# Late merges in two PSUM banks, late products in four, and a fold moved behind a block's update, in a two-layer graph network

## The chip, the core and the metric

The kernel runs on one core of a Trainium2 chip. The metric is the device time of one execution in microseconds (us). Times in the trace count from the start of the profiled execution's span.

## The reference

Two graph layers over N = 6250 nodes with D = 96 features and E = 200000 edges (sorted by destination):

```python
h = jnp.maximum(_layernorm(x), 0.0)
hid = relu(edge_attr @ W1.T + b1)
msg = (hid @ W2.T + b2) * h[src]
x = x + relu(h @ Ws.T + bs + segment_sum(msg, dst) @ Wn.T + bn)
h = jnp.maximum(_layernorm(x), 0.0)
x = x + segment_sum(h[src] @ W + b, dst) / clip(deg, 1, None)
```

The second layer is linear in h, so the kernel doesn't gather for it. It counts, during the first layer, how many edges lead from each source node to each destination, and later multiplies these counts with h.

## The kernel before, in words

**Main loop.** The edges are worked in 196 groups of 1024. GpSimd gathers the source rows of each group (L781), TensorE forms edge weights and sums per destination, VectorE and ScalarE build one-hot matrices and copy counts from PSUM to SBUF. The groups fall into 34 turns; a turn covers a window of at most 256 destination columns and keeps its counts as a matrix of 49 source tiles x 128 sources x 256 columns in f16. Counts are stored to `counts_dram` and loaded again when needed. The new features of the source nodes come in eight blocks (`ORDER` 7 to 0); of each, VectorE and ScalarE make three bf16 parts that add up to the f32 value (`parts1_rows`, 291 columns: three times 96 features and a one). As soon as a block is there, parts of the second layer are done in the main loop (64 early events).

**The late phase**, which the change touches, begins when the last group is summed. It has 35 late turns (`LATE`, here numbered 0 to 34), each a turn's counts over a stretch of source tiles: turn 0 has 46 tiles, turn 1 three, turns 2 to 5 seven, 6 to 11 three, 12 and 13 fourteen, 14 to 18 seven, 19 to 23 three, 24 to 27 fourteen, 28 to 31 seven, 32 to 34 three. Each late turn goes through:

- `late_apply` (L1121), TensorE: for each of the two halves m of the 256 columns one product per tile (L1049, 128 x 128 counts times 128 x 291 parts) into one PSUM bank. The bank comes from `banks` (L351), a ring of five: `apply_ps`, the two halves of `hid_ps`, and the two `count_ps`. It waits for the counts' load (`counts_in`), for block 0's update where the stretch begins at tile 0 (`dve_up`), and for the fold that frees the bank (L1128).
- `fold` (L1447), VectorE: adds the three parts, PSUM to SBUF (L1449), one per half.
- `select_nodes` (L1452), VectorE: two one-hot matrices that place the columns in the window (L1454).
- `merge` (L1067), TensorE: three matmul lines (L1075 to L1077, five to six instructions) into `merge_ps` (L350), one PSUM region of `agg_ps`. It waits for the select, both folds, and the add of the merge before (`merge_added`, L1072).
- `merge_add` (L1458), VectorE: loads the window's base into a register (L1459, on VectorE's sequencer) and adds the region to `acc[1]` in SBUF (L1463).
- At late turns 9, 13, 18, 23, 27, 32 and at the end, `last_products` (L1140, L1148) on TensorE, and one turn later `output` (L1640; L1645, L1647, L1651, L1654) on VectorE, finish a block of 7 tiles.

**Order.** The order on each engine is written out by hand. TensorE runs (L1151) for each turn r: products of r, then merge of r-1, then last products if due. VectorE runs (L1657) for each r: both folds of r, select of r, wait for the merge of r-1, its add, then the output if due. Ahead of that loop VectorE has the end of block 0's update mixed with turn 0's folds: `centers`, `variances`, fold of the first half, `normals` (L1521, L1523), fold of the second half, select, `rests` (L1528), `thirds` (L1532). Of that update ScalarE does L904, L908, L912 (needs `normals`) and L916 (needs `rests`). SP loads the counts of a turn into one of eight slots (L585) once the products of the turn eight before have ended.

Of the kernel before, what the change touches and what calls it, by code (L numbers as in the profile page):

```python
# [9 lines left out]
ALU = mybir.AluOpType  # L10
# [3 lines left out]
P = 128  # L14
# [9 lines left out]
D1 = D + 1  # L24
# [191 lines left out]
def gnn_program(nc, x, src_ids, src_cols, dst_ids, dst_flat, edge_flat, w1b, w2t, b2, wst, bs, wnt, bn, w, b, out):  # L216
# [12 lines left out]
    with ExitStack() as ctx:  # L229
# [118 lines left out]
        iota_ps = w_ps[:, 0:3, D:P]  # L348
        some_ps = agg_ps[:, W:W + MID * D].rearrange("p (q d) -> p q d", d=D)
        merge_ps = agg_ps[0:D1, W:W + CW]  # L350
        banks = [apply_ps[:, 0:R * D1], *[hid_ps[:, u * HALF:u * HALF + R * D1] for u in range(2)], *[t[:, 0:R * D1] for t in count_ps]]  # L351

        def hot_start(v, tile):
            return ((v % HOT_UNITS) * UT + tile) * (ROW + LOWS)
# [620 lines left out]
        def _(pe):  # L975
# [70 lines left out]
            def apply(job, bank, counts, tiles, m):  # L1046
                lo, hi = tiles
                for tile in range(lo, hi):
                    last = nc.tensor.matmul(bank, counts[:, tile - lo, m * P:(m + 1) * P], parts1_rows[:, tile, 0:R * D1],  # L1049
                                            start=(tile == lo), stop=(tile == hi - 1))  # L1050
                last.then_inc(applied, 1)
# [12 lines left out]
                    pe.wait_ge(folded, job)  # L1064
                apply(job, banks[0], counts, (e.lo, e.hi), m)

            def merge(event, u):  # L1067

                pe.wait_ge(selected, event + 1)
                pe.wait_ge(folded, 2 * event + 2)  # L1070
                if event > 0:
                    pe.wait_ge(merge_added, event)  # L1072

                common = NEAR[1][0]
                nc.tensor.matmul(merge_ps[:, common:CW], folds[u][:, 1, :], select[u][:, SPAN[1]], start=True, stop=False)  # L1075
                nc.tensor.matmul(merge_ps[:, common:P], folds[u][:, 0, :], select[u][:, common:P], start=False, stop=True)
                nc.tensor.matmul(merge_ps[:, 0:common], folds[u][:, 0, :], select[u][:, 0:common], start=True, stop=True).then_inc(merged, 1)  # L1077

            pe.wait_ge(w1_rows_in, 32)
            hidden(0)  # L1080
# [40 lines left out]
            def late_apply(r, m):  # L1121
                t, lo, hi = LATE[r]
                job = JOBS + CHUNKS * r + m
                if r > 0 and m == 0:
                    pe.wait_ge(counts_in[(r - 1) % RING], 16 * ((r - 1) // RING + 1))
                if lo == 0:
                    pe.wait_ge(dve_up, UPDATES * DVE_STEPS)
                pe.wait_ge(folded, max(JOBS, job - len(banks) + 1))  # L1128
                if r == 0:
                    pe.wait_ge(relu_done, GROUPS)  # L1130
                    pe.wait_ge(count_copied, FILL0[GROUPS])
                counts = ring[(r - 1) % RING] if r > 0 else stages[t % 2][:, lo:hi, :]
                apply(job, banks[(2 * r + m) % len(banks)], counts, (lo, hi), m)

            pe.wait_ge(added, GROUPS)
            update_products(w_ps, ORDER[-1], 0, SIZES[0]).then_inc(products_done, 1)
# [14 lines left out]
            for r in range(len(LATE)):  # L1151
                late_apply(r, 0)
                late_apply(r, 1)
                if r > 0:
                    merge(len(EVENTS) + r - 1, 1 + (r - 1) % 2)
                for n, k in enumerate(OUT_ORDER):
                    if r == OUTPUT[k]:
                        pe.wait_ge(merge_added, len(EVENTS) + WHOLE[k] + 1)
                        last_products(n, k)
            merge(len(EVENTS) + len(LATE) - 1, 1 + (len(LATE) - 1) % 2)  # L1160
            for n, k in enumerate(OUT_ORDER):
                if OUTPUT[k] == len(LATE):
                    pe.wait_ge(merge_added, len(EVENTS) + WHOLE[k] + 1)
# [55 lines left out]
        def _(dve):  # L1219
# [235 lines left out]
                                                   column_node[:, t * CHUNKS + m:t * CHUNKS + m + 1], None, ALU.is_equal)  # L1455
                last.then_inc(selected, 1)

            def merge_add(event, t):  # L1458
                base = dve.value_load(turn_base[0:1, t:t + 1], min_val=0, max_val=FRONT + NPAD)  # L1459
                if event > 0:  # L1460
                    dve.wait_ge(merge_added, event)
                to = acc[1][:, bass.ds(base, CW)]
                nc.vector.tensor_tensor(to, to, merge_ps, ALU.add).then_inc(merge_added, 1)  # L1463

            def hot_rows(v):
                c, unit = divmod(v, U)
# [164 lines left out]
            n = UPDATES - 1  # L1631
            centers(n)
            variances(n)
            fold(JOBS, 1, banks[0])
            normals(n)
            fold(JOBS + 1, 1, banks[1])
            select_nodes(len(EVENTS), LATE[0][0], 1)
            rests(n, k)
            thirds(n, k)
            def output(n, k):  # L1640

                o, done = (xb, rb)[n % 2], 4 * n
# [14 lines left out]
            for r in range(len(LATE)):  # L1657
                event, u = len(EVENTS) + r, 1 + r % 2
                if r > 0:
                    fold(2 * event, u, banks[2 * r % len(banks)])  # L1660
                    fold(2 * event + 1, u, banks[(2 * r + 1) % len(banks)])
                    select_nodes(event, LATE[r][0], u)
                    dve.wait_ge(merged, event)
                    merge_add(event - 1, LATE[r - 1][0])
                for n, k in enumerate(OUT_ORDER):
                    if r == OUTPUT[k] + 1:
                        if n == 0:
                            dve.wait_ge(x_fin_in, 16)
                        output(n, k)
            dve.wait_ge(merged, len(EVENTS) + len(LATE))  # L1670
            merge_add(len(EVENTS) + len(LATE) - 1, LATE[-1][0])
            for n, k in enumerate(OUT_ORDER):
                if OUTPUT[k] + 1 >= len(LATE):
                    output(n, k)
# [98 lines left out]
```

## Time and profile before

| | |
|---|---|
| time, median of 3 runs | 2160.93 us (2158.3 to 2162.1) |
| profiled execution | 2162.53 us, span 2160.7 us |
| TensorE busy | 1873.0 us (87%) |
| VectorE busy | 1612.6 us (75%) |
| GpSimd busy | 1541.9 us (71%) |
| ScalarE busy | 925.4 us (43%) |
| mean granted TensorE clock | 0.933 |

How to read it: PE is TensorE, PEld its weight loads, DVE VectorE, ACT ScalarE, POOL GpSimd, SP SyncE; a name with q behind it (DVEq) is the engine's sequencer. L1449 is line 1449 of the kernel. "Idle before" is the time in which the engine stood ahead of an instruction, and behind the arrow stands what ended it. The end of a matmul is modelled and overlaps the next one, so distances between starts are the safer measure on TensorE. A clock of 1.00 is 2.4 GHz, 0.50 is 1.2 GHz.

### The profile page before, as it was taken

The numbers are of one execution on the slowest core, as the hardware profiler recorded it, in microseconds if no ns is written. First come the engines' busy times: TensorE is split into PE (matmuls) and PEld (weight loads), VectorE is DVE, ScalarE is ACT, GpSimd is POOL, SyncE is SP. The second block draws the span as 40 slices with busy tenths as digits, with TensorE's granted clock in tenths as the row PEclk, the third lists the DMA queues.
The fourth block names the chain that finished last, engine by engine and source line by source line (L and its number), as shares of the span: only waits on it lengthen the run. The fifth ranks groups of instructions, "written<-read, shape, count | busy, mean of one in ns | idle before, by whom it ended". The sixth has DMA issues, their size and how long they took to land.

```text
span 2160.7 us, 44602 instructions
## 1 busy us (share of the span) xinstructions
PE 1873.0 (87%) x14133; PEld 1410.0 (65%) x14134; DVE 1612.6 (75%) x4932; ACT 925.4 (43%) x1601; POOL 1541.9 (71%) x1604
## 2 busy tenths in 40 slices
PE   1877988888889999999999998999898898887787
PEld 0764555555566667776767766677677677766666
DVE  7898868787678778776676776877677778787365
ACT  3214656666556555555455433433333334333100
POOL 7777777777777777777777777777777777777300
PEclk9887989999999999999989998999999999988899
DMA  6433645534444544544443344434434443443361
GB/s 167 121 93 109 205 150 182 184 115 144 140 114 135 175 128 126 157 140 128 132 112 96 94 117 112 138 110 124 145 96 112 123 112 108 127 112 88 99 208 51
DMA packets 177925, 277.03 MB, mean 128 GB/s; under 512 B 89319, under 2 KB 132375, under 8 KB 170698
## 3 DMA queue, kind: packets, MB, share of 16 engines
q1 hardware_dynamic: 122796, 139.40, 20.6%
q0 software_dynamic: 50016, 76.92, 16.1%
q10 hardware_dynamic: 4896, 57.94, 6.9%
q8 instruction: 121, 1.98, 0.4%
q14 instruction: 96, 0.79, 0.1%
HBM read 184.85 MB, written 89.26 MB: 127 GB/s over the span
## 4 chain that ended last, share of the span: by engine, by line
POOL 43%; PE 19%; issue 17%; DVE 14%; DMA 4%; ACT 1%; SPq 1%; POOLq 1%; DVEq 1%; ACTq 0%
POOL gat L781 42%; PE apply_ps L1049 4%; PE count_ps L1027 4%; PE w_ps L1014 3%; DMA gat<-node_table,idx 3%; PE agg_ps L1036 3%; DVE h_all L1475 2%; DVE arena L1550 2%; PE hid_ps L1005 2%; DVE h_all L1477 2%; PE hid_ps L1049 1%; DVE hot L1315 1%; PE count_ps L1049 1%; DMA arena<-edge_flat 1%; ACT stage_words L891 1%
## 5 line engine op out<-in xcount | busy, mean ns | idle before, releaser
L781 POOL DMA_INDIRECT gat<-node_table,idx x1563 | 1515.4, 970 | 481.3 <-issue 473.0
L891 ACT ACTIVATE stage_words<-count_ps 128x490 f32 (+6 forms) x1208 | 658.1, 545 | 891.4 <-PE count_ps L1027 792.3
L1475 DVE TENSOR_SCALAR h_all<-iota,num_now 128x490 f16<-128x490 f16 (+6 forms) x1568 | 621.0, 396 | 46.2 <-PE count_ps L1027 38.6
L1014 PE MATMUL w_ps<-w2t_sb,arena 97*128 97x96 f32 x3136 | 464.9, 298 | 195.4 <-DVE arena L1550 193.9
L1014 PEld LDWEIGHTS w_ps<-w2t_sb,arena 97*128 97x128 f32 x3136 | 442.4, 213 | 246.6 <-DVE arena L1550 224.7
L1027 PE MATMUL count_ps<-h_all 128*128 128x490 f16 (+6 forms) x2416 | 564.1, 340 | 18.4 <-ACT stage_words L891 12.0
L1477 DVE TENSOR_SCALAR h_all<-iota,num_now 128x256 f16<-128x256 f16 (+1 forms) x1568 | 449.3, 287 | 0.0
L1027 PEld LDWEIGHTS count_ps<-h_all 128*128 128x128 f16 x2416 | 220.7, 107 | 206.6 <-issue 102.0
L1550 DVE TENSOR_TENSOR arena<-w_ps,gat 128x768 f32<-128x768 f32 x196 | 186.4, 951 | 207.6 <-DMA gat<-node_table,idx 207.5
L1036 PE MATMUL agg_ps<-hot,arena 128*96 128x96 f32 x3136 | 320.8, 258 | 3.9 <-DVE acc L1488 3.9
L1036 PEld LDWEIGHTS agg_ps<-hot,arena 128*96 128x96 f32 x3136 | 307.1, 174 | 21.2 <-issue 8.5
L828 ACT ACTIVATE arena<-hid_ps 96x1024 f32<-96x1024 f32 x196 | 199.4, 1018 | 104.7 <-PE hid_ps L1005 101.6
L1005 PE MATMUL hid_ps<-arena 54*96 54x512 bf16 x1176 | 185.7, 426 | 47.1 <-DVE wst_sb L1297 47.1
L1049 PE MATMUL apply_ps<-parts_rows,stage_words 128*128 128x291 bf16 x1562 | 206.2, 287 | 0.0
L1315 DVE TENSOR_TENSOR hot<-w_ps,rel 128x768 f32<-128x768 f32 x196 | 185.9, 948 | 6.7 <-PE w_ps L1014 6.4
L1049 PEld LDWEIGHTS apply_ps<-parts_rows,stage_words 128*128 128x128 f16 x1562 | 151.5, 97 | 48.8 <-issue 0.4
L1049 PE MATMUL apply_ps<-parts_rows,acc 128*128 128x291 bf16 x1359 | 181.9, 287 | 0.0
L1449 DVE TENSOR_REDUCE merge_rows<-apply_ps 128x97 f32<-128x291 f32 x128 | 58.6, 458 | 164.4 <-PE apply_ps L1049 162.1
L1049 PEld LDWEIGHTS apply_ps<-parts_rows,acc 128*128 128x128 f16 x1359 | 131.6, 97 | 41.0
L1005 PEld LDWEIGHTS hid_ps<-arena 54*96 54x96 bf16 x1176 | 60.7, 128 | 134.3 <-issue 118.0
L1463 DVE TENSOR_TENSOR acc<-acc,agg_ps 97x256 f32 x99 | 41.2, 416 | 30.7 <-issue 22.3
L1488 DVE TENSOR_TENSOR acc<-acc,agg_ps 96x96 f32 x196 | 47.7, 243 | 19.4 <-PE agg_ps L1036 15.3
(172 smaller groups left out, 918.1 us busy)
## 6 DMA issues: line engine op xcount, KB each, us to landing
acc<-counts_dram SPq DMA_DIRECT2D x21, 1344.0 KB
gat<-node_table,idx POOLq DMA_INDIRECT x1563
edge_parts<-arena SPq DMA_DIRECT2D x196, 108.0 KB
arena<-edge_parts SPq DMA_DIRECT2D x392, 54.0 KB
arena<-edge_flat SPq DMA_DIRECT2D x49, 288.0 KB
counts_dram<-stage_words ACTq DMA_DIRECT2D x5, 2688.0 KB
counts_dram<-stage_words ACTq DMA_DIRECT2D x4, 3136.0 KB
acc<-counts_dram SPq DMA_DIRECT2D x9, 1152.0 KB
```

What stands on the lines that cost most here:

```text
L781: pool.indirect_dma_start(gat[s][:, j, :], None, table[0], bass.IndirectOffsetOnAxis(ap=idx[s][:, j:j + 1], axis=0)).then_inc(gat_in[s], 16)
L828: nc.scalar.activation(hid[0:D, :], hid_ps[0:D, :], ACT.Relu).then_inc(relu_done, 1)
L891: nc.scalar.activation(stages[t % 2][:, :, bass.ds(at_column + part * x.nodes, x.nodes)], count_ps[fill % BANKS][:, 0:x.keys].rearrange("p ...
L1005: last = nc.tensor.matmul(hid_ps[0:D, half * HALF:(half + 1) * HALF], w1_rows[rows, k, :], ea[s][rows, :], start=(k == 0), stop=(k == K3 - 1))
L1014: last = nc.tensor.matmul(w_ps[:, j, 0:D], hid[:, j * P:(j + 1) * P], w2t_sb[:, :], start=True, stop=True)
L1027: last = nc.tensor.matmul(count_ps[fill % BANKS][:, 0:x.keys].rearrange("p (q r) -> p q r", q=Q), low_hot(v, tile, part * P, (part + 1) * ...
L1036: last = nc.tensor.matmul(agg_ps[0:D, 0:W], msg[g % 2][:, j, :], hot32[g % 2][:, j, :], start=(j == 0), stop=(j == J - 1))
L1049: last = nc.tensor.matmul(bank, counts[:, tile - lo, m * P:(m + 1) * P], parts1_rows[:, tile, 0:R * D1], start=(tile == lo), stop=(tile == ...
L1315: nc.vector.tensor_tensor(to, iota_ps.unsqueeze(1).to_broadcast(shape), rel[:, g, :].unsqueeze(2).unsqueeze(3).to_broadcast(shape), ALU.is ...
L1475: nc.vector.tensor_scalar(key_hot(v, tile, x), iota16[:, 0:x.keys].rearrange("p (q r) -> p q r", q=Q), now[:, 0, j:j + 1], None, ALU.is_equal)
L1477: last = nc.vector.tensor_scalar(low_hot(v, tile, 0, x.parts * P), iota16[:, 0:x.parts * P], now[:, 1, j:j + 1], None, ALU.is_equal)
L1550: nc.vector.tensor_tensor(msg[g % 2], w_ps[:, :, 0:D], gat[s], ALU.mult).then_inc(msg_done, 1)
```

## The change

1. Late merges write in turns to two regions in two banks, `late_ps`: one in `agg_ps`, one in `apply_ps`. From the second late merge on, a merge waits for the add of the merge before the last one (`merge_added` at `event - 1`). Each add reads the region of its merge.
2. Late products and their folds use `late_banks = banks[1:]`, four banks, as `apply_ps` is taken by the merges. The wait for the fold (L1128) counts four accordingly. Early events keep `banks[0]` and `merge_ps`.
3. On VectorE the fold of turn 0's second half and turn 0's select stand behind `rests` and `thirds` of the last update (block 0).

```diff
+        late_ps = [agg_ps[0:D1, 0:CW], apply_ps[0:D1, 0:CW]]
         banks = [apply_ps[:, 0:R * D1], *[hid_ps[:, u * HALF:u * HALF + R * D1] for u in range(2)], *[t[:, 0:R * D1] for t in count_ps]]
+        late_banks = banks[1:]
...
-            def merge(event, u):
+            def merge(event, u, to=merge_ps):
                 pe.wait_ge(selected, event + 1)
                 pe.wait_ge(folded, 2 * event + 2)
+                late = event - len(EVENTS)
                 if event > 0:
-                    pe.wait_ge(merge_added, event)
+                    pe.wait_ge(merge_added, event - 1 if late > 0 else event)
                 common = NEAR[1][0]
-                nc.tensor.matmul(merge_ps[:, common:CW], folds[u][:, 1, :], select[u][:, SPAN[1]], start=True, stop=False)
+                nc.tensor.matmul(to[:, common:CW], folds[u][:, 1, :], select[u][:, SPAN[1]], start=True, stop=False)
...
-                pe.wait_ge(folded, max(JOBS, job - len(banks) + 1))
+                pe.wait_ge(folded, max(JOBS, job - len(late_banks) + 1))
...
-                apply(job, banks[(2 * r + m) % len(banks)], counts, (lo, hi), m)
+                apply(job, late_banks[(2 * r + m) % len(late_banks)], counts, (lo, hi), m)
...
-                    merge(len(EVENTS) + r - 1, 1 + (r - 1) % 2)
+                    merge(len(EVENTS) + r - 1, 1 + (r - 1) % 2, late_ps[(r - 1) % 2])
...
-            merge(len(EVENTS) + len(LATE) - 1, 1 + (len(LATE) - 1) % 2)
+            merge(len(EVENTS) + len(LATE) - 1, 1 + (len(LATE) - 1) % 2, late_ps[(len(LATE) - 1) % 2])
...
-            def merge_add(event, t):
+            def merge_add(event, t, of=merge_ps):
...
-                nc.vector.tensor_tensor(to, to, merge_ps, ALU.add).then_inc(merge_added, 1)
+                nc.vector.tensor_tensor(to, to, of, ALU.add).then_inc(merge_added, 1)
...
             centers(n)
             variances(n)
-            fold(JOBS, 1, banks[0])
+            fold(JOBS, 1, late_banks[0])
             normals(n)
-            fold(JOBS + 1, 1, banks[1])
-            select_nodes(len(EVENTS), LATE[0][0], 1)
             rests(n, k)
             thirds(n, k)
+            fold(JOBS + 1, 1, late_banks[1])
+            select_nodes(len(EVENTS), LATE[0][0], 1)
...
-                    fold(2 * event, u, banks[2 * r % len(banks)])
-                    fold(2 * event + 1, u, banks[(2 * r + 1) % len(banks)])
+                    fold(2 * event, u, late_banks[2 * r % len(late_banks)])
+                    fold(2 * event + 1, u, late_banks[(2 * r + 1) % len(late_banks)])
                     select_nodes(event, LATE[r][0], u)
                     dve.wait_ge(merged, event)
-                    merge_add(event - 1, LATE[r - 1][0])
+                    merge_add(event - 1, LATE[r - 1][0], late_ps[(r - 1) % 2])
```

## Rows read from the trace of the kernel before

**Rows 1.** The page's chain that ended last, shares by engine and by line.
```profile
POOL 43%; PE 19%; issue 17%; DVE 14%; DMA 4%; ACT 1%; SPq 1%; POOLq 1%; DVEq 1%; ACTq 0%
```

**Rows 2.** The chain in order of time where the late phase begins: start, us, what.
```profile
2023.10 0.94 POOL gat L781
...
2043.84 2.38 issue
```

**Rows 3.** Waits from 2031 us on: waiting, releaser, us in total, times, longest.
```profile
PE agg_ps L1075 <- DVE acc L1463: 12.6, 14, 2.8
```

**Rows 4.** Timeline around the hole: start, us, engine, line, tiles, count, idle before.
```profile
2039.19 0.44 ACT L912 ACTIVATE parts_rows<-xb 128x288 bf16<-128x288 f32 x1 [2.01 <-DVE xb L1523]
...
2043.87 0.46 DVE L1449 TENSOR_REDUCE hot<-hid_ps 128x97 f32<-128x291 f32 x1 [4.72 <-PE hid_ps L1049]
2044.25 0.52 DVE L1454 TENSOR_SCALAR hot<-iota,column_node 128x128 f32<-128x128 f16 x2
...
2045.66 0.46 DVE L1532 TENSOR_TENSOR parts_rows<-rb,parts_rows 128x288 bf16<-128x288 f32 x1 [0.52 <-ACT parts_rows L916]
...
2046.96 0.54 PE L1075 MATMUL agg_ps<-hot 128*97 128x224 f32 x2
```

**Rows 5.** Timeline of a short turn, TensorE and VectorE.
```profile
2061.01 0.59 PE L1075 MATMUL agg_ps<-hot 128*97 128x224 f32 x2 [0.60 <-DVE acc L1463]
...
2061.52 0.52 DVE L1454 TENSOR_SCALAR hot<-iota,column_node 128x128 f32<-128x128 f16 x2
2061.61 0.28 PE L1077 MATMUL agg_ps<-hot 128*97 128x32 f32 x2
...
2061.73 0.91 PE L1049 MATMUL hid_ps<-parts_rows,stage_words 128*128 128x291 bf16 x6
2062.66 0.42 DVE L1463 TENSOR_TENSOR acc<-acc,agg_ps 97x256 f32 x1 [0.62 <-issue]
2063.00 0.82 DVE L1449 TENSOR_REDUCE hot<-hid_ps 128x97 f32<-128x291 f32 x2
...
2063.23 0.59 PE L1075 MATMUL agg_ps<-hot 128*97 128x224 f32 x2 [0.59 <-DVE acc L1463]
```

**Rows 6.** Timeline of TensorE in a turn of fourteen tiles.
```profile
2074.92 0.54 PE L1075 MATMUL agg_ps<-hot 128*97 128x224 f32 x2
...
2075.59 3.67 PE L1049 MATMUL hid_ps<-parts_rows,arena 128*128 128x291 bf16 x28
2079.09 0.54 PE L1075 MATMUL agg_ps<-hot 128*97 128x224 f32 x2
```

**Rows 7.** The chain behind an output (L1654 began at 2086.51), in order of time.
```profile
2086.79 0.30 DVEq L1459
...
2088.54 0.34 DVE acc L1463
```

**Rows 8.** Timeline of TensorE: the merges of late turns 4, 8, 18 and 20.
```profile
2056.62 0.54 PE L1075 MATMUL agg_ps<-hot 128*97 128x224 f32 x2
...
2065.45 0.59 PE L1075 MATMUL agg_ps<-hot 128*97 128x224 f32 x2 [0.59 <-DVE acc L1463]
...
2097.09 0.54 PE L1075 MATMUL agg_ps<-hot 128*97 128x224 f32 x2
...
2102.97 0.59 PE L1075 MATMUL agg_ps<-hot 128*97 128x224 f32 x2 [2.09 <-DVE acc L1463]
```

**Rows 9.** The loads of counts (L585) from 2010 us on, issue to landing.
```profile
DMA to landing us min/median/max: 2.2/3.4/5.7
```

**Rows 10.** Timeline of TensorE: the first and the final last products.
```profile
2066.16 1.78 PE L1148 MATMUL w_ps<-w_sb,acc 97*128 97x97 f32 x14
...
2151.38 3.30 PE L1148 MATMUL w_ps<-w_sb,acc 97*128 97x97 f32 x14 [1.25 <-DVE acc L1463]
```

**Rows 11.** Windows: stretch, us, busy of PE, PEld, DVE, ACT, POOL (instructions), PEclk, DMA share, GB/s.
```profile
2058.00:2070.00 12.00, 9.63 (x76) 7.57 (x74) 8.09 (x25) 0.00 (x0) 0.00 (x0) 1.00 0.74 240
2151.40:2153.00 1.60, 1.60 (x8) 1.60 (x8) 0.00 (x0) 0.00 (x0) 0.00 (x0) 0.50 0.00 0
```

More of the change, by code:

```diff
@@ L1065, in early_apply @@
                 apply(job, banks[0], counts, (e.lo, e.hi), m)
-            def merge(event, u):
+            def merge(event, u, to=merge_ps):
                 pe.wait_ge(selected, event + 1)
                 pe.wait_ge(folded, 2 * event + 2)
+                late = event - len(EVENTS)
                 if event > 0:
-                    pe.wait_ge(merge_added, event)
+                    pe.wait_ge(merge_added, event - 1 if late > 0 else event)
                 common = NEAR[1][0]
-                nc.tensor.matmul(merge_ps[:, common:CW], folds[u][:, 1, :], select[u][:, SPAN[1]], start=True, stop=False)
-                nc.tensor.matmul(merge_ps[:, common:P], folds[u][:, 0, :], select[u][:, common:P], start=False, stop=True)
-                nc.tensor.matmul(merge_ps[:, 0:common], folds[u][:, 0, :], select[u][:, 0:common], start=True, stop=True).then_inc(merged, 1)
+                nc.tensor.matmul(to[:, common:CW], folds[u][:, 1, :], select[u][:, SPAN[1]], start=True, stop=False)
+                nc.tensor.matmul(to[:, common:P], folds[u][:, 0, :], select[u][:, common:P], start=False, stop=True)
+                nc.tensor.matmul(to[:, 0:common], folds[u][:, 0, :], select[u][:, 0:common], start=True, stop=True).then_inc(merged, 1)
             pe.wait_ge(w1_rows_in, 32)
@@ L1670, in _ @@
             dve.wait_ge(merged, len(EVENTS) + len(LATE))
-            merge_add(len(EVENTS) + len(LATE) - 1, LATE[-1][0])
+            merge_add(len(EVENTS) + len(LATE) - 1, LATE[-1][0], late_ps[(len(LATE) - 1) % 2])
             for n, k in enumerate(OUT_ORDER):
```

## The prediction

> **What bounds the kernel now.** I read the page's chain first [rows 1]: over the whole span GpSimd, with its gathers, carries 43% of the chain, and none of that is touched. So I followed the chain in order of time to where the gathers end [rows 2]: after 2024 us it runs through VectorE and TensorE alone, over the late products (L1049), the late merges (L1075) and the last products (L1148). The change acts only there, on the last 115 us. Then the waits of that stretch [rows 3]: TensorE waits at 14 merges for VectorE's add of the merge before, 12.6 us in sum, at most 2.8 at once (merges 5 to 8, 10, 15, 19 to 22, 29, 31, 33 and 34, if a merge is named by its late turn). The chain shows one more wait, 2.38 us ahead of the products of late turn 1 [rows 2]. These two are what the parts of the change bear on.
>
> **Term A, the fold moved behind the update.** TensorE ends the 46 products of turn 0's second half at 2043.84 and stands 2.38 us [rows 2]. It waits for the last step of block 0's update (L1532), since turn 1 reads tiles 0 to 2. On VectorE that step stands behind the fold of the second half, which can't begin before 2043.87; then come two selects until 2044.69, and L1528, ScalarE's L916 and L1532 until 2045.66+0.46 = 2046.12, 1.43 us for the three [rows 4]. TensorE goes on at 2043.84+2.38 = 2046.22. In the new order the three follow ScalarE's L912, done at 2039.19+0.44 = 2039.63, and end about 1.5 later, at 2041.1. So the operand is there 2.7 us before TensorE asks, and products of turn 1 start at 2043.84. Next late is the merge of turn 0: it needs the select that ends at 2044.77, plus 0.15 us from VectorE's end to TensorE's start (the add ends 2062.66+0.42 = 2063.08, the merge starts 2063.23 [rows 5]): 2044.92, where TensorE itself would be there at 2043.84+0.75 = 2044.59. Before, this merge started at 2046.96 [rows 4]. A = **2.04 us**; from both sides 0 and 2.38. I take 2.04, as each step has a row. The moved fold and two selects issue nothing on SP or ACT; SP's loads behind this point wait for the products, not for the fold.
>
> **Term B, the second bank for merges.** The prices, start to start [rows 4 to 6]: a product 0.125 us (14 in 1.75, 6 in 0.75); a merge 0.67, or 0.72 if it was waited for (2061.01 to 2061.73); its end 0.83 or 0.88 behind its start; from a merge's end to the add 0.78 (2061.89 to 2062.66, the register load among it); add 0.34 to the next fold, each fold 0.37, two selects 0.44, their end 0.08 later, so an add's start to the next select's end is 1.60.
> Before, a three-tile turn is the loop merge, 0.88, 0.78, add 0.42, 0.15, merge: 2.22 us, which is the distance of the merges in [rows 5]. TensorE alone needs 0.75+0.67 = 1.42, so each such wait, shown as 0.59, costs 0.80. With two banks the merge waits for its own select, and the adds overlap it. What then is late is a loop over two turns: select's end, 0.15, merge 0.88, 0.78, add, 1.60 = 3.41, so 1.70 a turn; VectorE alone would allow 1.52.
> Does the register load (L1459) run beside VectorE's earlier work? Behind an output it begins at 2086.79, 0.28 after L1654, and is over by 2087.09, while L1654, two folds and two selects keep the engine until 2088.54; the add follows there at once [rows 7]. So yes.
> Going through the late turns:
> 1. Merges 4 to 8 (turns 5 to 9 are short): 8.83 us before (2056.62 to 2065.45 [rows 8]). After, from merge 4 at 0: add 4 at 1.61, merge 5 at 1.42 (TensorE alone), select 6 ends 3.21, merge 6 at 3.36, add 5 at 3.13 behind select 6, select 7 ends 4.73, merge 7 at 4.88, add 6 at 5.02, merge 8 at 6.77. Gain 2.06.
> 2. Merge 10: 0.59 of wait, VectorE is free in time, TensorE goes on at 1.42 instead of 2.16. Gain 0.74.
> 3. Merges 15, 29: VectorE has an output (L1645 to L1654) ahead of the folds. The merge leaves at the select's end instead of the add's: 0.42-0.08 = 0.34 each. Gain 0.68.
> 4. Merges 19 with 20 and 33 with 34: the first wait goes, but the second merge stands behind an output, and TensorE only comes to it earlier and waits longer. 18 to 20 takes 5.88 us (2097.09 to 2102.97 [rows 8]), then 5.88-0.34. Gain 0.34 each, 0.68. Here the expected gain is given back.
> 5. Merges 20 to 22: 2x2.22 = 4.44 before, one two-turn loop of 3.41 after. Gain 1.03.
> 6. Merge 31: as merge 10, 0.75.
> The turns of seven and fourteen tiles are TensorE's own: merges 4.17 apart with 28 products [rows 6], which is 28x0.125+0.67, no wait, no gain. B = 2.06+0.74+0.68+0.68+1.03+0.75 = **5.94 us**. From both sides: nothing, and all 14 waits, 12.6+14x0.21 = 15.6 us.
>
> **Parts at nothing.** Four banks for products instead of five: before a product of turn r TensorE has done merge r-2, which needed both folds of turn r-2, and these free the bank even of four. The cover is that order; without it TensorE would wait for a fold ahead of its products too, at the least 0.15 us a time. Loads: the ring of eight is unchanged and each load lands within 5.7 us of its issue [rows 9]; it is issued when the products of eight turns before end, and seven turns between are at least 7x1.42 = 9.9 us. The tail behind merge 34 (0.88, 0.78, 0.42, last products, output) stays: its 14 products take 3.30 us where 1.78 is usual, at granted clock 0.50, 1.2 GHz, after TensorE had stood 2.8 us ahead of merge 34 and 1.25 behind it [rows 3, 10, 11]; the new wait is as long or longer, so I keep 3.30. Were the clock kept, 1.5 us more would go.
>
> A rule is weighed here. The granted clock is 1.00, 2.4 GHz, over the short turns 5 to 9 with their four waits [rows 11]. The Trainium skill (TensorE: Matmul & The Clock Gate, section A second HAM failure mode: psum-queue depth-cycling) says that cycling through PSUM banks leaves the engine idling so finely that its clock falls and rises between bursts. By that the merges' turns between two banks speak against this change, and the price would be that of the fourth rival; the trace has products cycling over five banks at full clock, so this rule isn't borne out so far. The sum keeps the full clock.
>
> **Sum.** 2.04+5.94 = 8.0 us. The profiled execution is 2162.53 us with a span of 2160.7; it becomes 2154.5 with a span of 2152.7. Its time lies 1.6 above the median of 2160.93, so the median becomes **2152.9**. A difference within 0.2% (4.3 us) can't be told from none here.
>
> **Rivals.**
> - **The register load doesn't run ahead in the steady loop** (0.10). Then an add comes 0.62 behind the select's end at the soonest (2062.04 to 2062.66), and a short turn stays at 0.62+1.60 = 2.22. For it: in steady turns the load does follow the select closely. Against: [rows 7]. In step 1 merge 8 then comes at 7.91 (1.14 lost), in step 5 merge 22 at 3.74 (0.33 lost): 2154.4.
> - **The second merge bank gives nothing** (0.08): VectorE, not the handover, sets the pace, or the wait is met again in the last add. Then only A stays: 2158.9, within 0.2%. For it: VectorE's share of steps 3 and 4, where nearly all comes back; against: it stands 0.62 us ahead of the steady add [rows 5]. The Trainium skill, same page, section HAM oscillation, reports for a thin matmul that "Adding PSUM double-buffering gave no further gain"; by that this rival would be the outcome.
> - **More than forecast** (0.06): the waits behind outputs go too, or the last clock stays up: 2149 to 2151.4.
> - **TensorE's clock falls** (0.04), the slower side: it enters turns 24 to 27 from the short turns 19 to 23 with new, differently spaced waits and gets 1.2 instead of 2.4 GHz. At the low level an instruction takes about twice as long (3.30 against 1.78 [rows 10]): four turns of 28x0.125+0.67 cost 16.7 more, 2169.6. It decides from about two such turns (8.3 us). Against: TensorE waits less than before nearly everywhere.
> - **It doesn't do what it says** (0.02): the first late merge keeps the old wait anyway; if the others were still held by the add of the merge before, the time would be as in the second rival.
>
> **Numbers.** My forecast has 0.70: 2152.9. Runs of before lie up to 2.6 us from their median (2158.3 against 2160.93). The range reaches up to the first rival with that spread, 2157.0, and down to a kept clock at the end, 2151.4-2.6 = 2148.8; outside lie the second, the fourth and the fifth rival and a little of the rest, not quite 0.2. Faster by over 0.2%: 0.70+0.10+0.06 = 0.86. Within 0.2%: 0.10. Slower: 0.04.
>
> **What the profile will show.** A: no hole at 2043.84, L1532 ending near 2041, merge 0 some 2.0 us earlier. B: the sum of merge waits falling from 12.6 us to about 8, and waiting for a select (L1454) in place of an add (L1463); short merges alternately 1.5 and 1.9 apart; waits at 10, 19, 31 and 33 gone, those at 20 and 34 longer (about 2.5 and 3.3). Wrong would be: merges still 2.22 apart, a product waiting for a fold, a granted clock under 1.00 before the last stage, or the products of a turn waiting for a load.

## The result, and the profile after

The changed kernel takes 2152.82 us (median of 10 runs) where the kernel before took 2161.71 (10 runs beside them): ratio 0.9957, 95% interval 0.9947 to 0.9967, which is 9.3 us less (7.1 to 11.5). The prediction was 2152.9 us and faster.

The profiled execution took 2155.82 us with this span (before 2162.53 and 2160.7):

```profile
span 2153.9 us, 44602 instructions
```

The number of instructions is the same, so the gain is in order and waiting. Both spans are cut below at events that both have. H is the time from the start of the second fold of turn 0 to merge 0, M that from merge 0 to merge 34.

| stretch, us | before | after | difference |
|---|---|---|---|
| start to the main loop's last add | 2031.11 | 2029.57 | -1.54 |
| from there to the second fold of turn 0 | 12.76 | 15.07 | +2.31 |
| H | 3.09 | 0.96 | -2.13 |
| M | 102.29 | 95.97 | -6.32 |
| merge 34 to the last products | 2.13 | 2.85 | +0.72 |
| from there to the end | 9.36 | 9.52 | +0.16 |

The differences add up to -6.80, the difference of the spans. H is term A, M is term B. The other four rows compare one execution with one other; for the first, the second and the fifth row other profiles of this case show that they are not the change's, and two of these three are TensorE's clock (see "The clock").

**H.** The timeline of VectorE and TensorE after, around the former hole (start, us, engine, line, tiles, count, idle before it):

```profile
2040.43 0.46 DVE L1533 TENSOR_TENSOR rb<-xb,parts_rows 128x288 f32<-128x288 f32 x1 [0.51 <-ACT parts_rows L916]
2041.41 0.46 DVE L1537 TENSOR_TENSOR parts_rows<-rb,parts_rows 128x288 bf16<-128x288 f32 x1 [0.52 <-ACT parts_rows L920]
2044.44 0.91 PE L1053 MATMUL count_ps<-parts_rows,stage_words 128*128 128x291 bf16 x6
2044.64 0.46 DVE L1454 TENSOR_REDUCE hot<-hid_ps 128x97 f32<-128x291 f32 x1 [2.77 <-PE hid_ps L1053]
2045.02 0.52 DVE L1459 TENSOR_SCALAR hot<-iota,column_node 128x128 f32<-128x128 f16 x2
2045.60 0.62 PE L1080 MATMUL agg_ps<-hot 128*97 128x224 f32 x2 [0.24 <-DVE hot L1459]
```

The update's last step (L1537, L1532 before) ends at 2041.87, the fold comes behind it, and the products of turn 1 follow those of turn 0 with no hole, where [rows 2] has 2.38 us. VectorE now stands 2.77 us and waits for the products. Merge 0 waits for nothing but its own selects.

**M.** The waits from 2025 us on (waiting, releaser, us in total, times, longest):

```profile
DVE acc L1468 <- issue: 11.1, 25, 0.8
...
PE agg_ps L1080 <- DVE hot L1459: 6.8, 6, 3.2
...
PE apply_ps L1080 <- DVE hot L1459: 0.9, 2, 0.5
```

Merges no longer wait for an add: 8 waits of 7.7 us in sum, all for a select, stand in place of 14 waits of 12.6 us [rows 3]. TensorE's merges 4 to 8, 18 to 22 and 34:

```profile
2055.33 0.54 PE L1080 MATMUL agg_ps<-hot 128*97 128x224 f32 x2
...
2056.75 0.54 PE L1080 MATMUL apply_ps<-hot 128*97 128x224 f32 x2
...
2058.58 0.62 PE L1080 MATMUL agg_ps<-hot 128*97 128x224 f32 x2 [0.26 <-DVE hot L1459]
...
2060.09 0.62 PE L1080 MATMUL apply_ps<-hot 128*97 128x224 f32 x2
...
2061.91 0.62 PE L1080 MATMUL agg_ps<-hot 128*97 128x224 f32 x2 [0.16 <-DVE hot L1459]
...
2092.22 0.54 PE L1080 MATMUL agg_ps<-hot 128*97 128x224 f32 x2
...
2093.63 0.54 PE L1080 MATMUL apply_ps<-hot 128*97 128x224 f32 x2
...
2097.68 0.62 PE L1080 MATMUL agg_ps<-hot 128*97 128x224 f32 x2 [2.46 <-DVE hot L1459]
...
2099.18 0.62 PE L1080 MATMUL apply_ps<-hot 128*97 128x224 f32 x2
...
2101.29 0.62 PE L1080 MATMUL agg_ps<-hot 128*97 128x224 f32 x2 [0.45 <-DVE hot L1459]
...
2141.57 1.06 PE L1080 MATMUL agg_ps<-hot 128*97 128x224 f32 x2 [3.21 <-DVE hot L1459]
...
2144.42 3.30 PE L1153 MATMUL w_ps<-w_sb,acc 97*128 97x97 f32 x14 [1.25 <-DVE acc L1468]
```

Short merges come 1.42, 1.83, 1.51 and 1.82 us apart, 6.58 in sum against 8.83 [rows 8]. From merge 18 to merge 20 it takes 5.46 against 5.88: the wait at 19 is gone, the one at 20 is 2.46 instead of 2.09, and so most of the gain is given back behind an output. The first two matmuls of merge 34 take 1.06 us, at clock 0.50, where they take 0.54 to 0.62 elsewhere.

VectorE's adds in the short turns:

```profile
2056.93 0.42 DVE L1468 TENSOR_TENSOR acc<-acc,agg_ps 97x256 f32 x1 [0.50 <-issue]
2058.44 0.42 DVE L1468 TENSOR_TENSOR acc<-acc,apply_ps 97x256 f32 x1
2060.26 0.42 DVE L1468 TENSOR_TENSOR acc<-acc,agg_ps 97x256 f32 x1 [0.22 <-issue]
2061.77 0.42 DVE L1468 TENSOR_TENSOR acc<-acc,apply_ps 97x256 f32 x1
```

Every second add has no idle time before it: the matrix was there, and VectorE was the late one. The others still idle for "issue", the register load that stands behind the merge's semaphore. This is the 0.78 of the prediction, now met every other turn.

**The clock.** Windows after (stretch, us, busy of PE, PEld, DVE, ACT, POOL with instructions, granted clock, DMA share, GB/s):

```profile
2031.00:2033.00 2.00, 2.00 (x11) 1.34 (x11) 1.35 (x4) 0.00 (x0) 0.00 (x0) 0.50 0.71 278
2033.00:2035.00 2.00, 2.00 (x11) 1.30 (x10) 0.71 (x3) 0.08 (x1) 0.00 (x0) 0.58 0.21 74
...
2050.00:2063.00 13.00, 12.58 (x103) 10.14 (x101) 10.69 (x34) 0.00 (x0) 0.00 (x0) 1.00 0.74 256
...
2139.00:2141.50 2.50, 0.00 (x0) 0.00 (x0) 2.35 (x7) 0.00 (x0) 0.00 (x0) 0.80 0.07 20
2141.50:2143.30 1.80, 1.60 (x6) 1.30 (x6) 0.34 (x2) 0.00 (x0) 0.00 (x0) 0.50 0.63 173
```

and the same stretch before:

```profile
2031.00:2033.00 2.00, 1.58 (x13) 1.42 (x14) 0.79 (x4) 0.00 (x0) 0.00 (x0) 0.97 0.42 95
```

Turn 0's products began at the low level, 1.2 GHz, and the clock rose some 5 us behind the main loop's last add; in the execution of before it was up at that add already. That is the +2.31, and it isn't the change's: over the fourteen profiles (before, after and the twelve kernels below) this stretch takes 12.8 us in seven, both with one merge bank (before, e3, e5) and with two (e7, e9, e11, e12), and 14.6 to 15.6 in the other seven, again with one (e1) and with two (after, e2, e4, e6, e8, e10). Nor is the +0.72, which is merge 34 at clock 0.50: e1, with one merge bank, has 2.82 us there, and e9, with two, 2.15. So this execution shows less than the runs do. The start varies too: in the fourteen profiles the main loop's last add begins between 2022.3 and 2031.1 us, though nothing ahead of it differs. Hence below the stretches H and M are compared, and the times only with their intervals.

### The profile page after: what moved, and what is told of

It reads as the page before. It is cut to its first block, busy times and chain, and to the rows that moved or that the text cites. A ratio compares the mean times of both kernels' runs of the same rounds, so it can differ in the third digit from the quotient of the medians.

```text
span 2153.9 us, 44602 instructions
## 1 busy us (share of the span) xinstructions
PE 1874.4 (87%) x14133; PEld 1410.8 (66%) x14134; DVE 1612.9 (75%) x4932; ACT 924.9 (43%) x1601; POOL 1540.5 (72%) x1604
## 4 chain that ended last, share of the span: by engine, by line
POOL 42%; PE 21%; issue 17%; DVE 13%; DMA 5%; ACT 1%; SPq 1%; POOLq 1%; DVEq 0%; ACTq 0%
POOL gat L785 42%; PE apply_ps L1053 4%; PE count_ps L1031 4%; PE w_ps L1018 4%; DMA gat<-node_table,idx 3%; PE agg_ps L1040 3%; DVE h_all L1480 2%; PE hid_ps L1009 2%; DVE arena L1555 2%; PE hid_ps L1053 2%; DVE h_all L1482 1%; PE count_ps L1053 1%; DVE hot L1320 1%; ACT stage_words L895 1%; PE w_ps L1153 1%
## 5 line engine op out<-in xcount | busy, mean ns | idle before, releaser
L1053 PE MATMUL apply_ps<-parts_rows,stage_words 128*128 128x291 bf16 x1472 | 193.6, 287 | 0.0
L1053 PE MATMUL apply_ps<-parts_rows,acc 128*128 128x291 bf16 x1328 | 177.5, 287 | 0.0
L1053 PEld LDWEIGHTS apply_ps<-parts_rows,stage_words 128*128 128x128 f16 x1472 | 142.7, 97 | 46.1
L1468 DVE TENSOR_TENSOR acc<-acc,agg_ps 97x256 f32 x82 | 34.1, 416 | 23.1 <-issue 13.1
```

## The experiments

My theory: A is the removed wait for the update and needs no second bank; B is the removed wait for the add, and short turns then go by VectorE's loop. The main rivals: the gain comes from something else in the change (the four banks, or the two banks without the later wait), or the register load was what held the loop.

### e1_fold: the moved fold alone

```diff
             normals(n)
-            fold(JOBS + 1, 1, banks[1])
-            select_nodes(len(EVENTS), LATE[0][0], 1)
             rests(n, k)
             thirds(n, k)
+            fold(JOBS + 1, 1, banks[1])
+            select_nodes(len(EVENTS), LATE[0][0], 1)
```

> The kernel before with only the second fold and turn 0's select moved behind L1532. H is the distance from the end of turn 0's products to merge 0 (before: 2043.84 to 2046.96 = 3.12), M the distance from merge 0 to merge 34 (before 102.29). Forecast theory: H about 1.0, M unchanged at 102.3, the time 2.1 us (0.10%) under that of before. Rival (the fold was covered anyway, or its gain is given back at the first merges): H near 3.1, or M longer by 2, and no gain.

Measured: 2159.34 us against 2161.23, ratio 0.9993 (0.9982 to 1.0004). The time alone doesn't tell the gain from none. The profile does: H is 0.95 against 3.09, a gain of 2.14. M is 103.06, 0.77 more than before, as the step 21 to 22 took 2.92 instead of 2.23 at a fallen clock (see the last section).

### e2_banks: two merge banks and four product banks, fold where it was

```diff
+        late_ps = [agg_ps[0:D1, 0:CW], apply_ps[0:D1, 0:CW]]
...
+        late_banks = banks[1:]
...
-                    pe.wait_ge(merge_added, event)
+                    pe.wait_ge(merge_added, event - 1 if late > 0 else event)
...
-                    merge_add(event - 1, LATE[r - 1][0])
+                    merge_add(event - 1, LATE[r - 1][0], late_ps[(r - 1) % 2])
```

> The changed kernel with the fold and the select back in front of L1528: only the two merge banks with their later wait, and four product banks. Forecast theory: H as before, 3.1, M about 96.0 as in the changed kernel, the time 6.3 us (0.29%) under before; with the first run the two gains add up to that of the change. Rival (the second bank gives nothing, the whole gain came from the fold and from chance): M near 102, time as before.

Measured: 0.9976 (0.9964 to 0.9989), 5.2 us. H is 3.09 as before, M is 96.80, 5.49 less, in spite of a fall of the clock in turns 20 to 22. With e1's gain in H this makes 7.6 us, where the changed kernel has 8.45 without that fall: the two parts add up, and neither needs the other.

### e3_four: the four product banks alone

```diff
+        late_banks = banks[1:]
...
-                pe.wait_ge(folded, max(JOBS, job - len(banks) + 1))
+                pe.wait_ge(folded, max(JOBS, job - len(late_banks) + 1))
...
-                apply(job, banks[(2 * r + m) % len(banks)], counts, (lo, hi), m)
+                apply(job, late_banks[(2 * r + m) % len(late_banks)], counts, (lo, hi), m)
```

> The kernel before with four product banks in place of five and nothing else. Forecast theory: each wait for a fold is already met by the merge in front, so H 3.1, M 102.3, the same time. Rival (the ring of four does hold TensorE, and the change pays for it): products wait for folds and M grows; at 0.15 us for each of the first products of 34 turns by up to 5 us.

Measured: 1.0000 (0.9985 to 1.0014). H is 3.09, no product waits for a fold, and the steps from merge to merge are those of before within 0.01 us, but for those of the clock's fall, 20 to 22, which alone bring M to 103.16. Giving up the fifth bank cost nothing.

### e4_oldwait: the whole change, but each merge waits for the add before it

```diff
                 if event > 0:
-                    pe.wait_ge(merge_added, event - 1 if late > 0 else event)
+                    pe.wait_ge(merge_added, event)
```

> The changed kernel with two merge banks, but each merge again waits for the add of the merge before. It tells the wait from the bank. Forecast theory: it is the wait that costs, so H 1.0, M back at 102.3, the time as with the moved fold alone, 2.1 us under before. Rival (TensorE's writes and VectorE's reads get quicker when they stand in different banks): M clearly under 102, towards 96.

Measured: 0.9994 (0.9981 to 1.0008). H is 0.96, M 103.23, here too with a fall of the clock in turns 20 to 22. The short merges, by the timeline of TensorE:

```profile
2051.08 0.59 PE L1080 MATMUL apply_ps<-hot 128*97 128x224 f32 x2 [0.59 <-DVE acc L1468]
...
2053.31 0.59 PE L1080 MATMUL agg_ps<-hot 128*97 128x224 f32 x2 [0.60 <-DVE acc L1468]
```

They take turns in the two banks and are still 2.23 apart. So alternating the banks alone does nothing: B is the wait that the second bank allows to be dropped. Of the change only A is left in this kernel.

### e5_load_before and e6_load_after: the register load ahead of the wait

The register load is put ahead of the wait for the merge, in the kernel before (e5) and in the changed one (e6; the lines are e5's):

```diff
                 base = dve.value_load(turn_base[0:1, t:t + 1], min_val=0, max_val=FRONT + NPAD)
+                if wait:
+                    dve.wait_ge(merged, event + 1)
...
-                    dve.wait_ge(merged, event)
-                    merge_add(event - 1, LATE[r - 1][0])
+                    merge_add(event - 1, LATE[r - 1][0], wait=True)
```

> The kernel before, with only one edit: in the late phase VectorE loads the window's base into the register ahead of the wait for the merge instead of behind it. It prices the register load as the term of the loop. Forecast theory (the loop of a short turn holds 0.78 from the merge's end to the add, most of it the load): short merges 1.6 to 1.7 apart instead of 2.22, M (merge 0 to merge 34) 95.8 instead of 102.3, merge 34 to the last products 1.6 instead of 2.1, the time 6 to 7 us under before, so as much as the second bank gives. Rival (the 0.78 is the time of a semaphore to be seen and of the add to be issued, not of the load): merges stay 2.2 apart, no gain.

> The changed kernel with the same early load. Forecast theory: with two banks the two-turn loop loses 0.6 as well, so short merges are 1.42 to 1.51 apart (TensorE's or VectorE's own work) and waits are left behind outputs only; M 92.3 instead of 96.0, 4 us under the changed kernel, 12 under before. Rival (VectorE was the bound of short turns already): M stays at 96.

Measured: e5 0.9963 (0.9950 to 0.9976), e6 0.9928 (0.9915 to 0.9941), the largest gain of all: 15.6 us (12.8 to 18.4). The timelines of e5, with one merge bank:

```profile
2052.55 0.54 PE L1075 MATMUL agg_ps<-hot 128*97 128x224 f32 x2
2053.56 0.42 DVE L1465 TENSOR_TENSOR acc<-acc,agg_ps 97x256 f32 x1
2054.13 0.59 PE L1075 MATMUL agg_ps<-hot 128*97 128x224 f32 x2
```

and of e6:

```profile
2057.67 0.54 PE L1080 MATMUL apply_ps<-hot 128*97 128x224 f32 x2
2059.08 0.54 PE L1080 MATMUL agg_ps<-hot 128*97 128x224 f32 x2
```

In e5 a short turn is 1.58: the add starts 1.01 behind the merge's start, not 1.65 [rows 5], and the same loop of merge, add, merge closes that much sooner. It is more than the load that moves; the same line of the changed kernel has a further step on VectorE's sequencer, register operations (minimum, median and maximum in ns):

```profile
L1464 DVEq FUSED_REGOPS  x35: 190/190/190, 2046.9 to 2143.6; - x35
```

With the load's median of 305 ns this makes 0.50 us of the 0.64. In e6 a short turn is 1.41, TensorE alone, and merges wait 4.75 us in all. M is 96.18 in e5 and 93.58 in e6, with a fall of the clock in each; e6 was to have 92.3 and took 2.43 and 2.13 for the two steps of that fall. So the load's place was worth as much as the second bank (96.18 against 95.97), without costing one, and both together took 8.7 us out of M where the sum of the two is 12.4: in a short turn TensorE's own 1.41 is then the limit. The stretches of e6 hold 2.1 in H and 9.3 from merge 0 to the last products, with some 1.3 more lost to the fall of its clock; the interval of the times begins at 12.8, so they say somewhat more than the stretches of this one execution.

### e7_two: two banks for products instead of four

```diff
-        late_banks = banks[1:]
+        late_banks = banks[1:3]
```

> The changed kernel with two banks for late products in place of four. It asks whether banks for products could be the cover of the change. Forecast theory: TensorE may now be no more than a turn ahead of the folds, so products wait where VectorE has an output: the steps from merge 10 to 11, 14 to 15 and 28 to 29 grow to 6.9, 4.1 and 4.1, all others stay; M 100.2, 4.3 us over the changed kernel. Rival (products never get ahead, the banks don't matter): M 96.

Measured: 0.9971 (0.9961 to 0.9982), M 101.79 where 100.2 was forecast. Now products do wait for a fold; merge 14 to 15 and 28 to 29 take 4.09 and 4.08 as forecast, but 10 to 11 takes 8.37 instead of 6.85. The timeline and a window of the first turn of fourteen tiles say why:

```profile
2068.83 3.44 PE L1053 MATMUL hid_ps<-parts_rows,acc 128*128 128x291 bf16 x14 [2.51 <-DVE hot L1454]
```

```profile
2070.00:2072.00 2.00, 2.00 (x10) 1.26 (x9) 0.00 (x0) 0.00 (x0) 0.00 (x0) 0.50 0.33 76
```

The clock was at 1.2 GHz behind a wait of 2.51 us, and 14 products took 3.44 us, not 1.75. So four banks cost nothing because each is folded in time; two aren't enough, and M is then only 0.5 us under that of the kernel before. The times say 6.3 us in all (3.9 to 8.4), more than H's 2.1 and this 0.5; that the fall of the clock, some 1.5 us, isn't in every execution could be why, but that is only argued.

### e8_outputs: the output behind the selects of the next turn

```diff
                     select_nodes(event, LATE[r][0], u)
+                    for n, k in enumerate(OUT_ORDER):
+                        if r == OUTPUT[k] + 2:
...
+                            output(n, k)
                     dve.wait_ge(merged, event)
                     merge_add(event - 1, LATE[r - 1][0], late_ps[(r - 1) % 2])
-                for n, k in enumerate(OUT_ORDER):
-                    if r == OUTPUT[k] + 1:
...
```

> The changed kernel with each of VectorE's outputs moved behind the folds and the select of the next turn, ahead of that turn's wait for the merge. It tests that the waits left at merges 15, 20, 29 and 34 are for a select that stands behind an output. Forecast theory: the waits at 15 and 29 vanish (steps of 2.4), the one at 20 moves to 21 (steps 1.8 and 3.7), the step to merge 34 falls from 4.05 to 1.8, but the last add then waits for the output; merge 0 to the last products 95.1 instead of 98.0 (98.8 with the slow clock at the end), 3 us under the changed kernel. Rival (VectorE's total work is what bounds it there): the waits come back elsewhere and the time stays.

Measured: 0.9952 (0.9937 to 0.9968). M is 94.29 against 95.97. Steps 14 to 15 and 19 to 20 are 2.41 and 1.84, so the waits behind outputs go as meant, but 20 to 21 is 3.82, as forecast (3.7), and merge 34 to the last products is 3.42 instead of 2.85, as the final add now stands behind an output:

```profile
2138.76 0.42 DVE L1468 TENSOR_TENSOR acc<-acc,agg_ps 97x256 f32 x1 [0.34 <-DVE acc L1468]
2139.24 3.20 PE L1153 MATMUL w_ps<-w_sb,acc 97*128 97x97 f32 x14 [2.51 <-DVE acc L1468]
```

Merge 0 to the last products is 97.71 against 98.82, where 95.1 was forecast: 1.1 us, which its time can't tell from the changed kernel's. Part of the shortfall is a fall of the clock behind merge 21 (0.51 from 2095 to 2097 us), so one profile doesn't settle what the outputs' place is worth. The wait at merge 21 and the one ahead of the last products show that some of an output's work is only moved.

### e9_select2: two more selects in each late turn

They write to tiles that nothing reads any more, so the result is the same and VectorE has 0.44 us more in a turn.

```diff
                     select_nodes(event, LATE[r][0], u)
+                    for m in range(CHUNKS):
+                        spare = gat_rows[r % S][:, 0:2 * FAR].bitcast(F32)
+                        nc.vector.tensor_scalar(spare[:, SPAN[m]], iota16[:, NEAR[m][0]:NEAR[m][1]], column_node[:, 0:1], None, ALU.is_equal)
```

> The changed kernel with VectorE's two selects done a second time in each late turn, into spare SBUF, behind the select's signal and ahead of the add: 0.44 us more of VectorE's work a turn, nothing more on TensorE. It asks how near VectorE's own work lies to the bound of a short turn. Forecast theory: VectorE alone then needs 1.52+0.44 = 1.96, over the 1.70 of the two-turn loop, so the short merges stand 1.95 apart instead of 1.5 and 1.8 in turns, M is 97.1 instead of 96.0, all turns of seven and fourteen tiles keep their length: 1.2 us over the changed kernel though 15 us of work were added. Rival (VectorE's work is on the path in every turn): 34x0.44, up to 15 us more.

Measured: M 97.03, forecast 97.1; 0.9956 (0.9941 to 0.9972). Short merges, by the timeline:

```profile
2049.59 0.62 PE L1080 MATMUL agg_ps<-hot 128*97 128x224 f32 x2 [0.26 <-DVE hot L1459]
...
2051.53 0.62 PE L1080 MATMUL apply_ps<-hot 128*97 128x224 f32 x2 [0.29 <-DVE hot L1459]
...
2053.48 0.62 PE L1080 MATMUL agg_ps<-hot 128*97 128x224 f32 x2 [0.29 <-DVE hot L1459]
```

They are an even 1.94 and 1.95 apart, each waiting for its select: VectorE is the bound of a short turn once it has 0.44 more. M grows by 1.06 us for 15 us of added work, so in most turns VectorE's work isn't on the path.

### e10_filler: matmuls in the wait ahead of merge 34

26 matmuls are issued in the long wait, into the region that merge 34 then overwrites.

```diff
+            pe.wait_ge(merge_added, len(EVENTS) + len(LATE) - 2)
+            for n in range(26):
+                nc.tensor.matmul(agg_ps[:, 0:CW], ring[(len(LATE) - 2) % RING][:, 0, 0:P], parts1_rows[:, 0, 0:CW], start=True, stop=True)
             merge(len(EVENTS) + len(LATE) - 1, 1 + (len(LATE) - 1) % 2, late_ps[(len(LATE) - 1) % 2])
```

> The changed kernel with 26 more matmuls (256 columns) on TensorE between merge 33 and merge 34, into the region that merge 34 overwrites: they add nothing to the result and fill the wait behind the output. Forecast theory (the clock falls because TensorE stands there): granted clock 1.00 at merge 34, merge 34 to the last products 2.1 instead of 2.85, and the last products 1.78 instead of 3.30 if 1.25 us of waiting doesn't matter; 2.2 us under the changed kernel, or 0.7 if only the merge keeps its clock. Rival (the fall has nothing to do with the wait): 1.06 for the first matmuls of merge 34 and 3.30 for the last products as before.

Measured: 0.9950 (0.9931 to 0.9969); M 95.68, merge 34 to the last products 2.15 instead of 2.85. The timeline and a window:

```profile
2140.89 0.62 PE L1080 MATMUL agg_ps<-hot 128*97 128x224 f32 x2 [0.37 <-DVE hot L1462]
...
2143.04 2.84 PE L1153 MATMUL w_ps<-w_sb,acc 97*128 97x97 f32 x14 [1.25 <-DVE acc L1471]
```

```profile
2143.00:2145.00 2.00, 1.96 (x11) 1.96 (x12) 0.00 (x0) 0.00 (x0) 0.00 (x0) 0.64 0.03 8
```

Merge 34 has the full clock here. It has it in before, e4, e6 and e9 too, without any filler, so this profile doesn't show that the filler kept it. The last products still met the low clock, behind the 1.25 us wait, and the hoped-for 1.78 us didn't come.

### e11_best and e12_best_fill: the parts put together

e11 has e6's load and e8's order, with block 4's output put three turns later. e12 adds 17 matmuls, into a bank that nothing reads any more, between merge 34 and the last products.

```diff
-OUTPUT = {k: min(WHOLE[k] + 2, len(LATE)) for k in OUT_ORDER}
+OUTPUT = {k: min(WHOLE[k] + (5 if k == 4 else 2), len(LATE)) for k in OUT_ORDER}
...
             merge(len(EVENTS) + len(LATE) - 1, 1 + (len(LATE) - 1) % 2, late_ps[(len(LATE) - 1) % 2])
+            for n in range(17):
+                nc.tensor.matmul(late_banks[(2 * len(LATE)) % len(late_banks)], ring[(len(LATE) - 2) % RING][:, 0, 0:P], parts1_rows[:, 0, 0:R * D1], start=True, stop=True)
```

(the last lines in e12 alone)

> The changed kernel with three edits together: register loads ahead of the wait for the merge, outputs behind the next turn's select, and the last products of the block 4 at late turn 21 instead of 18, so that VectorE's output falls into turn 23, ahead of the long ones. Forecast theory, by the same walk: short merges 1.42 apart, M 87.8, merge 34 to the last products 2.9 (the add waits for the output), together 90.7 instead of 98.8: 8 us under the changed kernel, 16 to 17 under before (0.77%). Rival (waits only move, as between merges 19 and 20): under 4 us.

> As the run before, with 17 more products (291 columns) on TensorE behind merge 34, into a bank that is folded already, while VectorE does the output and the last add. Forecast theory: TensorE then never stands long near the end, the last products take 1.78 instead of 3.3, 1.5 us less. Rival: the clock falls all the same, or the products stand in the way and the last ones start later; no gain.

Measured: e11 0.9933 (0.9917 to 0.9948), e12 0.9934 (0.9921 to 0.9948). Neither is told from e6. M is 91.61 in e11, forecast 87.8. One step holds nearly all of that miss: 22 to 23 takes 9.38, where e6 has 5.79. By TensorE's timeline of e11 and a window:

```profile
2097.03 2.32 PE L1153 MATMUL w_ps<-w_sb,acc 97*128 97x97 f32 x14 [1.78 <-DVEq L1660]
```

```profile
2097.00:2099.00 2.00, 1.97 (x14) 2.00 (x15) 1.26 (x2) 0.00 (x0) 0.00 (x0) 0.77 0.67 263
```

I had left out that block 3's last products need VectorE to have read those of block 4 out of the same bank, and that output now lies in the same turn. This wait is 1.78 of the 3.59 us; the rest goes with the clock, which fell to 0.50 from 2098 us on. Block 3 one turn later should avoid the wait; that wasn't tried. e12's timeline and window at the end:

```profile
2136.67 1.80 PE L1153 MATMUL w_ps<-w_sb,acc 97*128 97x97 f32 x14 [0.52 <-DVE acc L1472]
```

```profile
2137.00:2139.00 2.00, 1.48 (x14) 1.31 (x12) 0.42 (x3) 0.00 (x0) 0.00 (x0) 1.00 0.29 78
```

The 14 products take 1.80 us at clock 1.00, where e11's take 2.94 and those of the kernel before 3.30 [rows 10]. The 1.14 us to e11 are too little for the times to show.

## Why the prediction was right

- **Term A**: forecast 2.04, measured 2.13 in the profile and 2.14 in e1 alone. There is no hole, the update's last step is over at 2041.87 (forecast 2041.1; the clock rose late here, which shifted this stretch), and merge 0 stands behind its select.
- **Term B**: forecast 5.94, measured 6.32 in M, and 6.61 in e10, which differs from the changed kernel only behind merge 33. By steps of the walk: merges 4 to 8 6.58 (forecast 6.77); merge 10's step 1.41 (1.42); 14 to 15 and 28 to 29 3.05 and 3.04, each 0.42 to 0.43 less than before (0.34); 18 to 20 and 32 to 34 5.46 (5.54); 20 to 22 3.61 (3.41), 3.33 in e10; merge 31's step 1.41.
- **The term that was mis-sized** is the handover of 0.15 us from a select to a merge, which I had read off an add. From the select's end (2045.54) to the merge (2045.60) it is 0.06 us, and so at each of the 8 waits. That made the steps behind outputs gain 0.08 more each, and a loop over two short turns 3.33 (1.51 and 1.82) instead of 3.41. In the other direction went step 20 to 22: one register load took 0.589 us, where the 35 of this phase have a median of 0.305, and the add behind it came 1.06 after the merge's end instead of 0.78.

```profile
L1464 DVEq TENSOR_LOAD <-turn_base x1: 589/589/589, 2098.6 to 2098.6; - x1
...
L1464 DVEq TENSOR_LOAD <-turn_base x35: 300/305/589, 2046.5 to 2143.2; - x35
```

  (by source line, minimum, median and maximum in ns; e10 has 1.82 for the step 21 to 22 that took 2.11 here). Loads of 0.48 to 0.96 us turn up in e4, e5, e6, e8, e11 and e12 too. What delays them stays open.
- **Parts at nothing**: e3 has them at 0.0 us (-3.0 to 3.2), and no product waits for a fold; e7 shows the cover by taking it away. No products wait for a load.
- **The tail**: the prediction kept "0.88, 0.78, 0.42" behind merge 34. That missed by 0.72, since the merge itself ran at clock 0.50 in this execution. The 3.30 stood.
- **The sum** was -8.0 us; A and B are -8.45 in the profile, and the times say -9.3 (-7.1 to -11.5). The profiled spans differ by only 6.8: the execution after spent 2.31 us more at the low clock in turn 0 and 0.88 more behind merge 34, and its main loop ended 1.54 earlier.
- **Luck**: that the median of 2152.82 lies within 0.1 us of the forecast 2152.9 says little. The ten runs of before have a median of 2161.71, not 2160.93, and the gain is 1.3 us more than was forecast, with an interval of 4.4 us.
- **The rivals**: the first, that the load doesn't run ahead, falls. Adds stand without idle time in the rows above, and merges 4 to 8 take 6.58 us where it had 7.91. Yet the load's place in the loop mattered more than the prediction gave it: it is worth a bank (e5). It was priced only as something that might get worse, never as something to move. "The second merge bank gives nothing" falls by e2, and with it the fifth rival, as no merge waits for an add any more; e4, where they do wait, has 0.9994, within the 0.2% that these two rivals named. "More than forecast" didn't come as put either: the waits behind outputs stayed (2.46 and 3.21 us) and so did the 3.30. The Trainium skill (TensorE: Matmul & The Clock Gate, section HAM oscillation) reports that adding double-buffered PSUM gave no further gain. This kernel shows otherwise: with the second bank M is 6.32 us shorter. "The clock falls" didn't come as put: turns 24 to 27 came 4.03 to 4.17 apart, as before. The Trainium skill's rule of depth-cycling (TensorE: Matmul & The Clock Gate, section A second HAM failure mode: psum-queue depth-cycling) would have had the clock fall and rise with the merges' turns between two banks. The traces don't agree: after has clock 1.00 in the short turns (2050 to 2063 us, above), and so has e6, whose short turns of 1.41 us go through six banks:

```profile
2045.00:2062.00 17.00, 16.75 (x140) 13.63 (x137) 13.57 (x43) 0.00 (x0) 0.00 (x0) 1.00 0.59 203
```

- Of the signs that would have made it wrong, a granted clock under 1.00 ahead of the last stage did show: in this execution at turn 0's products and from 2140 us on, just ahead of merge 34, and in other executions amid the short turns, as the last section tells, with and without the second bank.

## What to carry over

Where two engines hand work to each other in a loop, walk the loop instruction by instruction, with the sequencer's own ones (register loads, waits) in it, and ask of each whether it must stand inside. A second buffer, and a register load with its register operations (some 0.5 us) put ahead of a wait, each took the same 6 us out here, one at the price of a bank. And look at what stands behind every wait removed: the 14 waits cost 15.6 us by the prediction's own bound, and M became 6.3 us shorter, as an output or a select was the next thing late.

## What was not expected of the hardware

- The granted clock fell to 0.50 for a few us around a wait behind an output, at merge 20 in e1, e2, e3, e4, e5 and e6 (waits of 1.9 to 2.5 us) and at merge 21 in e8 (2.2 us). The two steps behind it took 0.7 to 1.7 us longer than like steps at the full clock. In e11 and e12 it fell behind their wait of 1.8 us ahead of block 3's last products, in e7 around the 2.51 us shown above. In before, after, e9 and e10 it stayed at 1.00 through these turns. e1, e3 and e5 have one merge bank, so the falls aren't the change's. Two windows, of e1:

```profile
2104.00:2106.00 2.00, 1.84 (x9) 1.53 (x9) 1.22 (x5) 0.00 (x0) 0.00 (x0) 0.50 0.58 154
```

  and of e2:

```profile
2095.00:2097.00 2.00, 2.00 (x11) 1.70 (x10) 1.62 (x5) 0.00 (x0) 0.00 (x0) 0.55 0.57 165
```

  Why it falls in one profile and not in another with nearly the same waits stays open; there is one profile of each kernel.
- Ahead of e10's last products TensorE had worked at clock 1.00 and then stood 1.25 us; they ran at 0.64 and took 2.84 us. In e12 it had matmuls in that time and stood 0.52 us; they ran at 1.00 and took 1.80. That the shorter wait is the cause fits, but with one profile each, and other edits in e12, it isn't shown.
- From the main loop's last add to turn 0's second fold the fourteen profiles take 12.76 to 15.63 us, though TensorE has the same work in all of them there: in seven the clock is up within 0.4 us of that add, in the others it rises some 4 to 6 us later. Spans of single executions can't be compared more finely than that.
